# Two recurrent layers in one loop: biases over 128 rows, spread input products, waits moved to ScalarE, and the forget sum ahead of the second layer's high part

## The edit

The bias products take all 128 rows: rows 64 to 127 of their two operands are zeros. They are issued one bank at a time in the first three steps of a chunk, and the input products are dealt out anew over the steps. Two waits of VectorE, on GpSimd's sums, stand in ScalarE's stream. VectorE adds the forget gate's parts before the second layer's high part, which its low part now follows at once.

```diff
-        bias_rows = sb("bias_rows", [2 * LOW, P], F16)
+        bias_rows = sb("bias_rows", [P, P], F16)
-        chosen = sb("chosen", [2 * LOW, NG * CH * S], F16)
+        chosen = sb("chosen", [P, NG * CH * S], F16)
...
+            pool.memset(chosen[2 * LOW:P, :], 0.0).then_inc(chosen_ready, 1)
...
             def slot(t):
                 u = t - LAG
                 c, tt = t // CH, t % CH
+                if tt == 0 and c >= 2 and t < STEPS:
+                    act.wait_ge(x1_sum, c - 1)
+                if tt == 0 and u // CH >= 2:
+                    act.wait_ge(out_ready, u // CH - 1)
                 if t < STEPS:
                     act.wait_ge(z_i_ready, t + 1)
...
-                if l0 and tt == 0 and c >= 2:
-                    dve.wait_ge(x1_sum, c - 1)
-                if u > 0 and (u - 1) % CH == 0 and (u - 1) // CH >= 2:
-                    dve.wait_ge(out_ready, (u - 1) // CH - 1)
...
-                if 0 < u:
-                    second_high(u - 1)
                 if l0:
                     dve.wait_ge(f_summed, t + 1)
                     add_parts(z_f, s_f[p0][:, tt], z_f_ready)
                 if 0 < u:
+                    second_high(u - 1)
                     second_low(u - 1)
...
-                if tt == 0 and (more or have_x1):
-                    biases_in(other)
-                if tt == 1:
-                    first_inputs(4, 16)
-                if tt == 2:
-                    first_inputs(20, 32)
-                if tt == 3:
-                    second_inputs(4, 16)
+                if more or have_x1:
+                    if tt == 0:
+                        biases_in(other, 0)
+                        first_inputs(0, 4)
+                        biases_in(other, 3)
+                    if tt == 1:
+                        biases_in(other, 1)
+                        first_inputs(12, 18)
+                    if tt == 2:
+                        biases_in(other, 2)
+                        first_inputs(24, 28)
+                    if tt == 3:
+                        second_inputs(4, 12)
...
                 if tt == 0:
-                    first_inputs(0, 4)
+                    first_inputs(4, 12)
                 if tt == 1:
-                    first_inputs(16, 20)
+                    first_inputs(18, 24)
                 if tt == 2:
+                    first_inputs(28, 32)
                     second_inputs(0, 4)
                 if tt == 3:
-                    second_inputs(16, M1 * PER)
+                    second_inputs(12, M1 * PER)
```

More of the change, by code:

```diff
@@ L233, in x_group @@
                 split(xs[:, g * XG * S:(g + 1) * XG * S], x_scaled, x_parts, g % 2, XG, g + 1, x_up, x_hi, x_split)
-            pool.wait_ge(chosen_ready, 6)
+            pool.wait_ge(chosen_ready, 7)
             pool.wait_ge(dma_x0, 16)
@@ L413, in tile, with biases_in @@
                 return wparts[n][:, q, k, m * P:(m + 1) * P]
[L415 to L418, removed]
+            def biases_in(par, n):
+                banks, first, count = BANKS[n]
+                mm(banks[par][:, 0:count * SECTION].rearrange("p (n q) -> p n q", q=PART)[:, :, 0], bias_rows[:, :],
+                   chosen[:, first * SPAN:(first + count) * SPAN], start=True)
             def first_layer(par):
@@ L450, in recurrent @@
                 return ins
-            pe.wait_ge(chosen_ready, 6)
+            pe.wait_ge(chosen_ready, 7)
             pe.wait_ge(bias_ready, 1)
-            biases_in(0)
+            for n in range(len(BANKS)):
+                biases_in(0, n)
             pe.wait_ge(lo_ready, 1)
```

## What the kernel has to compute

```python
# first layer, for every step
a = x_t @ Wx + b + prev_h @ Wh
i, f, o = sigmoid(a[:, :256]), sigmoid(a[:, 256:512]), sigmoid(a[:, 512:768])
g = tanh(a[:, 768:])
next_c = f * prev_c + i * g
next_h = o * tanh(next_c)
# second layer, for every step of x + first layer's output
hidden, output = split(sigmoid(concat([x_t, h]) @ w_W + w_b), 2)
memory = x_t @ wx_W + wx_b + hidden * (h @ wh_W + wh_b)
h_new = output * h + (1 - output) * tanh(memory)
```

## The kernel as it stood

| | us |
|---|---|
| median of 3 runs | 1283.69 (1283.25 to 1284.02) |
| the profiled execution's time | 1283.11 |
| its span | 1281.1 |
| TensorE busy | 1139.2 (89%) |
| VectorE busy | 1121.4 (88%) |
| ScalarE busy | 884.1 (69%) |
| GpSimd busy | 312.5 (24%) |
| starts of the input gate's recurrent products in one stretch (second step of a chunk first) | 641.35, 643.78, 646.13, 648.49, 650.97 |
| bias products of one chunk on the chain that ended last (starting at 649.45) | 0.21, 0.11, 0.16, 0.06 |
| forget sigmoid of the fourth step: start, time | 647.20, 0.22 |

### One profiled run, no edit

One profiled execution on the slowest core, in us unless ns is written; L12 is line 12 of the kernel. 1 busy time (PEld: TensorE's weight loads), 2 busy tenths in 40 slices (PEclk: granted clock), 3 DMA queues, 4 the chain that ended last, 5 costly groups with the idle time before them and its releaser, 6 DMA issues.

```text
span 1281.1 us, 86943 instructions
## 1 busy us (share of the span) xinstructions
PE 1139.2 (89%) x36360; PEld 1032.8 (81%) x36360; DVE 1121.4 (88%) x8208; ACT 884.1 (69%) x4102; POOL 312.5 (24%) x1074
## 2 busy tenths in 40 slices
PE   4899999999999999999999999999999999999995
PEld 3788888888888888888888888888888888888884
DVE  5888888888888888888888888888888888888886
ACT  4677777777777777777777777767777776777774
POOL 3122222222221222221222221222222222212211
PEclk8999999999999999999999999999999999999997
DMA  6000000000000000000000000000000000000000
GB/s 248 4 8 8 9 4 9 8 8 9 8 4 9 8 9 9 4 8 8 9 8 8 5 8 8 9 8 9 4 9 9 8 8 9 4 8 9 8 9 6
DMA packets 6072, 17.64 MB, mean 14 GB/s; under 512 B 784, under 2 KB 4912, under 8 KB 5296
## 3 DMA queue, kind: packets, MB, share of 16 engines
q1 hardware_dynamic: 5680, 12.09, 2.5%
HBM read 7.89 MB, written 4.19 MB: 9 GB/s over the span
## 4 chain that ended last, share of the span: by engine, by line
PE 63%; DVE 31%; issue 4%; ACT 1%; DMA 0%; DVEq 0%; POOLq 0%; POOL 0%; ACTq 0%
PE b_g_hid L410 24%; PE b_i L410 17%; PE b_o_mem L410 12%; PE b_f_out L410 10%; DVE z_hid L301 8%; DVE h_parts L383 6%; DVE h_parts L391 5%; DVE z_out L301 4%; DVE h_all L385 3%; DVE h_parts L339 1%; DVE h_parts L335 1%; DVE z_i L301 1%; DVE h_all L329 0%; DMA stage<-wx 0%; DVE wx_parts L296 0%
## 5 line engine op out<-in xcount | busy, mean ns | idle before, releaser
L410 PE MATMUL b_g_hid<-h_parts,wh_parts 128*128 128x32 f16 x8192 | 367.0, 177 | 18.8 <-DVE h_parts L339 18.5
L410 PE MATMUL b_o_mem<-h_parts,wh_parts 128*128 128x32 f16 x8192 | 360.0, 176 | 0.0
L410 PE MATMUL b_f_out<-h_parts,wh_parts 128*128 128x32 f16 x8192 | 360.0, 176 | 0.0
L410 PEld LDWEIGHTS b_g_hid<-h_parts,wh_parts 128*128 128x128 f16 x8192 | 274.8, 96 | 58.9 <-DVE h_parts L339 41.0
L410 PE MATMUL b_i<-h_parts,wh_parts 128*128 128x32 f16 x4096 | 187.6, 178 | 107.2 <-DVE h_parts L391 90.4
L410 PEld LDWEIGHTS b_o_mem<-h_parts,wh_parts 128*128 128x128 f16 x8192 | 277.4, 96 | 0.0
L410 PEld LDWEIGHTS b_f_out<-h_parts,wh_parts 128*128 128x128 f16 x8192 | 277.4, 96 | 0.0
L410 PEld LDWEIGHTS b_i<-h_parts,wh_parts 128*128 128x128 f16 x4096 | 136.4, 96 | 167.9 <-DVE h_parts L391 167.9
L241 POOL TENSOR_TENSOR xs<-h_all,xs 128x64 f32<-128x64 f32 x128 | 40.8, 319 | 912.3 <-DVE h_all L385 912.3
L267 ACT ACTIVATE i_gate<-z_i 128x16 f32<-128x16 f32 x512 | 110.5, 216 | 143.5 <-DVE z_i L301 143.5
L301 DVE TENSOR_REDUCE z_i<-b_i 128x16 f32<-128x32 f32 x512 | 98.2, 192 | 79.1 <-PE b_i L410 50.0
(11 more groups left out here) (55 smaller groups left out, 2217.7 us busy)
## 6 DMA issues: line engine op xcount, KB each, us to landing
out<-xs SPq DMA_DIRECT2D x32, 128.0 KB, 1.7
xs<-x SPq DMA_DIRECT2D x1, 3840.0 KB, 17.0
stage<-wx SPq DMA_DIRECT2D x1, 1024.0 KB, 4.8
stage<-wh SPq DMA_DIRECT2D x1, 1024.0 KB, 5.6
stage<-wx SPq DMA_DIRECT2D x1, 768.0 KB, 7.0
stage<-wh SPq DMA_DIRECT2D x1, 768.0 KB, 8.4
xs<-x SPq DMA_DIRECT2D x1, 256.0 KB, 5.1
bias<-biases SPq DMA_DIRECT2D x2, 8.0 KB, 4.3
```

The source lines that it names most:

```text
L410: return nc.tensor.matmul(o, w, rhs, start=start, stop=True, skip_group_check=True)
```

## On the chip

Run time went up by 2.2%.

The change made the kernel slower: 1312.0 us (median of 4 runs, 1311.75 to 1312.15) against 1283.9 us, a ratio of 1.022 (95% interval 1.020 to 1.024).

The account below looks back on a forecast made before the run. It took a loop of latencies in each step, not one engine's busy share, as the bound. 1283.7 + 46 - 27 gave about 1302 us; it predicted 1301, 8 times in 10 between 1276 and 1314.

Parts of the forecast that it names:

- the loop of latencies: In each step, a loop of latencies bounds the kernel, not one engine's busy share; 2.35 us between steps.
- The places in the step: VectorE's starts within a step in the new order: high near 0.91 us, low 1.12, gates' product 1.21, scan 1.41.
- the gap between high and low: On VectorE, low follows high by 0.22 us; the forget sum filled that gap, which in the new order stands empty.
- the forget sum that can't move up much: On VectorE, the forget sum's products make it ready only about 0.83 us into the step, against a start at 0.85.
- the rival that the prediction named: The empty gap on VectorE hides behind unseen slack, only the gains count: about 1259 us; chance of faster 0.2.
- ScalarE can't use an earlier forget sum: On ScalarE, the forget sigmoid ends its row of three just before the scan, so an earlier z_f brings nothing.
- the two paths named: The hidden gate's products, which wait for low, and the cell scan both come later; the loop grows about 0.09 us.
- The gains from the moved waits and the bias products: VectorE's waits and the first step's bias lump go: at most 0.13 + 0.08 us in four steps, 27 us over 128 chunks.
- the cost of the order: VectorE's new order lengthens the loop by about 0.09 us in each of 512 steps, 46 us.
- the gains alone: The case in which VectorE's new order costs nothing and only the gains count: about 1259 us.

## Looking back

### Why the prediction was right, and by how much it was off

The main cause: VectorE adds the forget gate as the first of a row of operations that used to start without it. The forget products are the third group of eight on TensorE, so the forget sum can't start before 0.80 us into a step. The high part of the second layer's state, which needs none of them, now starts at 0.91 us and not at 0.76, and behind it stand two pairs in which the second needs the first's result, the high part to the low part (0.20 us from start to start) and the product of the gates i and g to the cell scan (0.20 us). The scan starts at 1.41 us and not at 1.32, and a step without other trouble takes 2.45 us and not 2.35. With the whole change but the old order of VectorE the kernel took 1254.8 us, so the new order costs 57 us in the finished kernel. With the new order kept and the forget sum made ready 0.08 us sooner, by leaving out the low part of its weights and doing as many products into unread columns, it took 1277.0 us: 35 of the 57 us are this wait. Of the other 22 us, 16 lie in the first step of a chunk (2.488 against 2.364 us), of which more below.

Point by point:

- That the loop of latencies bounds a step, and not a busy share, was right: the busy shares of TensorE and VectorE are the same before and after, while the steps of a chunk grew by 0.23 us together.
- The places in the step were right to 0.01 us: high forecast near 0.91, low near 1.12, product near 1.21, scan near 1.41; measured 0.91, 1.11, 1.21 and 1.41. That the first came out so exactly is in part luck: the forget sum came 0.03 us earlier than forecast (0.80 against about 0.83), and high followed it 0.03 us later than the forecast left room for (0.11 against 0.08).
- The prediction gave two reasons for the growth: the gap between high and low that then stands empty, and the forget sum that can't move up much because its products come late. The second is the one that costs. The sum moved from 0.85 to 0.80 us only. With it made ready at 0.72, and the gap as empty as before, 35 us came back, and a third or fourth step took 2.360 us against 2.352 in the old order: the gap itself costs at most 0.01 us. Filling it with the output gate's sum gained nothing (1313.5 us), because that sum had filled the place between the product and the scan. So the rival that the prediction named, an empty gap that hides behind slack, was right about the gap and wrong about the time.
- The slack is ScalarE's row. The prediction said that ScalarE can't use an earlier forget sum, because its forget sigmoid ends just before the scan. That was so before (0.03 us before the scan's start). In the kernel after, the sigmoid ends 0.16 us before it, and the scan waits for VectorE's product of the gates: so high moved by 0.15 us, but the scan only by 0.09.
- Of the two paths named, the hidden gate's products and the cell scan, the scan's sets the end. In a fourth step of the kernel after, the first layer's high part starts 0.16 us after the hidden gate's sum, though an independent neighbour can follow in 0.08 to 0.13 us; it starts 0.03 us after the end of the cell's tanh.
- The gains from the moved waits and the bias products, put at 27 us at most, were right for the old order: 29 us. The two waits alone gave 9 us, the biases and dealt products alone nothing (1283.0 us), and only together do they clear the first step of a chunk (2.49 to 2.364 us).
- The term that was mis-sized is the cost of the order, put at 0.09 us in each of 512 steps, 46 us. It was 57: 0.10 us in the second to fourth steps and 0.153 in the first (2.517 against 2.364 us). The time missed by about 11 us, 1301 forecast and 1312 measured. Its own terms, 1283.7 + 46 - 27, give 1302.7 us and not 1301, and the gains alone would give 1257 and not 1259.

What the first step loses beyond the others was not tested by a run that takes its likely cause away, but the traces of all eight kernels agree on it. In the kernel after, the gates' product of a first step takes 0.23 us and the next sum starts 0.16 us behind it; in a fourth step these are 0.17 and 0.08 to 0.09. GpSimd begins a subtraction with two inputs 0.09 us ahead of that product. In five kernels the product of a first step starts 0.07 to 0.10 us behind that subtraction and takes 0.23 us (median). In the other three it starts just ahead of one and takes 0.16 to 0.18; one of them is the kernel after with the old order, whose product starts 0.02 us ahead. The second layer's high part does the same: 0.02 to 0.03 us behind a conversion of GpSimd, in three kernels, it takes 0.22 to 0.23 us, and in the other five 0.17 to 0.18. With the output gate's sum in the gap it is the low part, 0.01 us behind the subtraction, that takes 0.28. In the kernel with the early forget sum both are long, and its first step keeps 2.488 us and not 2.36. That GpSimd's operations are the cause is argued from these rows and not shown.

Gains and cost can't be taken one by one and added. Counted from the kernel before, the order alone costs 31 us, and the waits and products then give 2.5 us: a late input-gate sum costs nothing when the forget sum waits longer anyway, and bias products ahead of the hidden gate's cost nothing when the cell's tanh ends later still. Counted the other way they give 29 us and the order costs 57. Both ways end at 1312.

### What to carry to other kernels

In a queue that runs in order, an operation that waits on another engine belongs behind those that don't: ask of each operation in the row when its inputs are there, and put the latest last. Pairs in which one needs the other's result want something independent between them, but look at what the filler was already filling. When two waits end close together, undo both in one run before calling either worthless, and measure a part of a change beside the other parts, not only alone.

### What the runs showed of the hardware

On VectorE, operations of this size that don't depend on each other start 0.08 to 0.13 us apart, while the recorded duration of one is 0.17 to 0.23; a dependent one starts 0.20 to 0.22 us after the one it needs, 0.03 us after its recorded end (the second layer's high part in the kernel after: 661.71 + 0.17, the low part 661.91). The Trainium skill, "VectorE: DVE Perf Modes", section "Rules for kernel authors", advises for chained operations to minimize their count and not the semaphores. No run here changed their count. With count and semaphores the same, the order of the operations alone moved the time from 1254.8 to 1312.0 us, and a wait for a semaphore wasn't free either, as the next paragraph shows.

A wait that is placed in front of an operation has a price of its own even where nothing is waited for any more. Ahead of VectorE's input-gate sum a wait for GpSimd cost 0.07 us (in a second step of the kernel before the sum started 0.48 us after its products' start, in a fourth step, without the wait, 0.41), though the trace names the products, and not GpSimd, as what released the sum. In ScalarE's stream, two such waits moved the input-gate sigmoid from 0.23 to 0.31 us behind that sum.

The same VectorE operation took 0.17 us in a fourth step and 0.23 in a first one. The kernel after, first step, the product of two SBUF inputs beside GpSimd's subtraction:

```profile
664.37 0.51 POOL L230 TENSOR_TENSOR x_parts<-x_scaled,x_parts 128x32 f16<-128x32 f32 x2
664.37 0.18 DVE L347 SCALAR_TENSOR_TENSOR h_parts<-h_all,h_parts 128x16 f16<-128x16 f32 x1
664.46 0.23 DVE L372 TENSOR_TENSOR cell_pairs<-i_gate,g_new 128x16 f32<-128x16 f32 x1
...
664.62 0.18 DVE L309 TENSOR_REDUCE z_o<-b_o_mem 128x16 f32<-128x32 f32 x1
664.73 0.22 DVE L377 TENSOR_TENSOR_SCAN cell_pairs<-f_pairs,cell_pairs 128x32 f32<-128x32 f32 x1
```

The same place with VectorE's old order, where the product starts first:

```profile
626.84 0.18 DVE L373 TENSOR_TENSOR cell_pairs<-i_gate,g_new 128x16 f32<-128x16 f32 x1
626.86 0.51 POOL L230 TENSOR_TENSOR x_parts<-x_scaled,x_parts 128x32 f16<-128x32 f32 x2
```

And the second layer's high part, with one SBUF input, in a first step of the kernel before (0.18 us in the fourth step):

```profile
649.13 0.37 POOL L224 CAST x_parts<-x_scaled 128x32 f16<-128x32 f32 x2
...
649.31 0.23 DVE L335 TENSOR_SCALAR h_parts<-h_all 128x16 f16<-128x16 f32 x1
```

The Trainium skill, "Advanced Engine Details and Errata", section "GPSIMD Details", says that GpSimd shares a read and a write interface with VectorE and conflicts with VectorE's instructions that have two SBUF inputs or run in a 2-port perf mode. These rows agree in that the product, with two such inputs, got 0.06 us longer. But two inputs don't decide it here: the high part with one input got 0.05 us longer, and the cell scan with two kept its 0.22 us beside GpSimd's subtraction. Whether the high part ran in a 2-port mode is not shown, and no run here took GpSimd's operations away.
